# Edge convolution over 400,000 edges: per-chunk helpers in batches of 13, loops written out, the octet masked on VectorE

### What is the reference?

```python
h = relu(layernorm(x))
x_i, x_j = h[dst], h[src]
m = relu(concat([x_i, x_j - x_i]) @ W1 + b1) @ W2 + b2
out = segment_max(m, dst, num_segments=12500)
return x + where(isneginf(out), 0.0, out)
```

### Which lines change?

Source indices are loaded in batches of 13 chunks into 3 buffers (before: per chunk into 26 slots), and the waits on them are per batch. Flags (`keep`) are made on ScalarE for 13 chunks at once, with two buffers; keys are split, converted and the octets marked on VectorE for 13 chunks at once. The hardware loops over chunks (26 chunks an iteration, waits on register values) are written out on all engines. The octet is masked by one VectorE product, in place of eight ScalarE activations. The increment of `chunk_open`, on which nothing waits, goes. The counting semaphore `a_free` goes; loads of `a_fill` wait on `fill_step`. Picks beyond the last chunk are left out.

```diff
             # GpSimd
-            with pool.Fori(1, ITERS) as i:
-                for k in range(RING):
-                    pool.wait_ge(z_turned, (i * RING + k - RING + 1) * GROUPS)
-                    pool.wait_ge(src_loaded[k // 2], (i + 1) * 32)
-                    pool.sem_inc(chunk_open, 1)
-                    gather_chunk(k)
+            def gather_chunk(c, tiles=GATHERED, done=None):
+                q, j = divmod(c, BATCHED)
+                if j == 0:
+                    pool.wait_ge(src_loaded[q % SRC_RING], (q // SRC_RING + 1) * 16)
+                ...
+            for c in range(RING, CHUNKS + 1):
+                pool.wait_ge(z_turned, (c - RING + 1) * GROUPS)
+                gather_chunk(c)        # the tail: TAIL tiles
             # ScalarE
-            def mask(c, k):
-                act.wait_ge(picked, c + 1 + FREE)
-                act.wait_ge(octets_marked, c + 1 + FREE)
-                act.wait_ge(chosen, c + FREE)
-                for o in range(OCTET):
-                    last = nc.scalar.activation(masked[:, o, :], ps_g[:, k % 2, o * C:(o + 1) * C], ACT.Copy,
-                                                scale=octet_is[:, k % RING, o:o + 1])
-                last.then_inc(octet_masked, 1)
             def step(c, k, tiles=CHUNK):
-                if tiles == CHUNK:
-                    flags(c + FILL_AHEAD, k + FILL_AHEAD)
+                if (c + FLAGS_AHEAD) % BATCHED == 0 and c >= BATCHED - FLAGS_AHEAD:
+                    flags((c + FLAGS_AHEAD) // BATCHED)
                 ...
-                if tiles == CHUNK:
-                    mask(c + CHOOSE_AHEAD, k + CHOOSE_AHEAD)
             # VectorE
+            def split_keys(q):
+                half = q % 2
+                column = src_idx[:, q % SRC_RING, :, CHUNK - 1]
+                dve.wait_ge(src_loaded[q % SRC_RING], (q // SRC_RING + 1) * 16)
+                link(nc.vector.tensor_scalar(key_bits[:, 0, :], column, 3, None, ALU.logical_shift_right))
+                link(nc.vector.tensor_scalar(key_bits[:, 1, :], column, OCTET - 1, None, ALU.bitwise_and))
+                if q >= 2:
+                    dve.wait_ge(keys_spread, (q - 1) * BATCHED + FREE)
+                nc.vector.tensor_copy(key_octet[:, half, :, :], key_bits[:, :, :]).then_inc(keys_split, 1)
+                ...   # octet_is of 13 chunks in one is_equal
-            def choose(c, k):
+            def choose(c):
+                dve.wait_ge(picked, c + 1 + FREE)
+                nc.vector.tensor_tensor(masked[:, :, :], ps_g[:, c % 2, :].rearrange("p (o c) -> p o c", c=C),
+                                        octet_is[:, c % RING, :].rearrange("p (o c) -> p o c", c=1)
+                                        .to_broadcast((P, OCTET, C)), ALU.mult).then_inc(octet_masked, 1)
                 dve.wait_ge(octet_masked, c + 1 + FREE)
-                nc.vector.tensor_reduce(rows[:, k, W - C:W], masked[:, :, :].rearrange("p o c -> p c o"),
+                nc.vector.tensor_reduce(rows[:, c % RING, W - C:W], masked[:, :, :].rearrange("p o c -> p c o"),
                                         AX_X, ALU.add).then_inc(chosen, 1)
             # TensorE
-            with pe.Fori(0, ITERS) as i:
-                for k in range(RING):
-                    step(i * RING + k, k)
-            step(CHUNKS, 0, TAIL)
+            for c in range(CHUNKS):
+                step(c, c)
+            step(CHUNKS, CHUNKS, TAIL)
```

More of the change, by code:

```diff
@@ L61, in edge_conv @@
     GATHERED = CHUNK - 1
-    FILL_AHEAD = 3
+    BATCHED = 13
+    BATCHES = -(-(CHUNKS + 1) // BATCHED)
+    SRC_RING = 3
+    SPLIT_AHEAD, FLAGS_AHEAD = KEYS_AHEAD + 2, 4
+    assert RING == 2 * BATCHED and CHUNKS % BATCHED == 0
     PAGES_FIRST = PAGES // 2 + 1
@@ L85, in edge_conv @@
         zt = sb("zt", [P, GROUPS, 512])
-        src_idx = sb("src_idx", [P, RING, CHUNK], I32)
-        same = sb("same", [P, TILES + (FILL_AHEAD + 1) * CHUNK])
-        keep = sb("keep", [P, KEEP, 2, CHUNK])
+        src_idx = sb("src_idx", [P, SRC_RING, BATCHED, CHUNK], I32)
+        same = sb("same", [P, TILES])
+        keep = sb("keep", [P, 2, 2, BATCHED * CHUNK])
         dst_all = sb("dst_all", [P, TILES + 1], I32)
@@ L148, in edge_conv @@
         octets = sb("octets", [P, OCTET])
-        key_bits = sb("key_bits", [P, 2, 2], I32)
-        key_octet = sb("key_octet", [P, 2, 2])
+        key_bits = sb("key_bits", [P, 2, BATCHED], I32)
+        key_octet = sb("key_octet", [P, 2, 2, BATCHED])
         key_is = dst_all[:, 0:PAGES * P].bitcast(BF16).rearrange(
@@ L210, in edge_conv @@
         same_ready = sem("same_ready")
-        src_first = sem("src_first")
-        chunk_open = sem("chunk_open")
-        src_loaded = [sem(f"src_loaded{s}") for s in range(RING // 2)]
+        src_loaded = [sem(f"src_loaded{s}") for s in range(SRC_RING)]
         gathered = [sem(f"gathered{s}") for s in range(RING)]
         a_loaded = [sem(f"a_loaded{s}") for s in range(AE_RING)]
-        a_free = sem("a_free")
+        carry_set = sem("carry_set")
         keep_ready = sem("keep_ready")
@@ L245, in edge_conv @@
         chosen = sem("chosen")
-        bits_split = sem("bits_split")
-        bits_converted = sem("bits_converted")
+        keys_split = sem("keys_split")
         octet_masked = sem("octet_masked")
@@ L280, in _, with load_src @@
                              x_nodes[:, q * PJ:(q + 1) * PJ, :]).then_inc(x_loaded[q], 16)
-            sp.dma_start(src_idx[:, :, :].rearrange("p r k -> p (r k)"),
-                         src_lanes[:, 0:RING * CHUNK]).then_inc(src_first, 16)
+            def load_src(q):
+                tiles = min(BATCHED * CHUNK, TILES - q * BATCHED * CHUNK)
+                sp.dma_start(src_idx[:, q % SRC_RING, :, :].rearrange("p k t -> p (k t)")[:, 0:tiles],
+                             src_lanes[:, q * BATCHED * CHUNK:q * BATCHED * CHUNK + tiles]
+                             ).then_inc(src_loaded[q % SRC_RING], 16)
+            for q in range(SRC_RING):
+                load_src(q)
             sp.dma_start(dst_all[:, 1:], dst_lanes).then_inc(dst_loaded, 16)
@@ L322, in _ @@
                 load_page(g)
-            for k in range(RING // 2):
-                sp.sem_inc(src_loaded[k], 32)
             for half in range(2):
@@ L329, in _ @@
             sp.wait_ge(page_part, PAGES * PARTS)
[L330 to L337, removed]
-                for k in range(RING):
[L339 to L344, removed]
-            for k in range(RING):
[L346 to L358, removed]
+            for c in range(CHUNKS + 1):
+                if c % BATCHED == 1 and SRC_RING <= c // BATCHED + 2 < BATCHES:
+                    q = c // BATCHED + 2
+                    over = (q - SRC_RING) * BATCHED + BATCHED - 1
+                    sp.wait_ge(gathered[over % RING], (over // RING + 1) * 16 * GATHERED)
+                    sp.wait_ge(keys_split, q - SRC_RING + 1)
+                    load_src(q)
+                tiles = CHUNK if c < CHUNKS else TAIL
+                if c >= 1:
+                    sp.wait_ge(fill_step, (c - 1) * CHUNK + 1)
+                sp.dma_start(a_fill[:, c % AE_RING, 0:tiles * C],
+                             a_lanes[:, c * W:c * W + tiles * C]).then_inc(a_loaded[c % AE_RING], 16)
+            sp.wait_ge(picked, CHUNKS + FREE)
             sp.wait_ge(head_stored, 16)
@@ L389, in _ @@
                 pool.dma_start(w2_diag[h * C:(h + 1) * C, h, :], W2).then_inc(w2_loaded, 16)
-            def gather_chunk(slot, tiles=GATHERED, done=None):
+            def gather_chunk(c, tiles=GATHERED, done=None):
+                q, j = divmod(c, BATCHED)
+                if j == 0:
+                    pool.wait_ge(src_loaded[q % SRC_RING], (q // SRC_RING + 1) * 16)
                 for t in range(tiles):
                     nc.gpsimd.indirect_dma_start(
-                        out=rows[:, slot, t * C:(t + 1) * C], out_offset=None,
-                        in_=b_table, in_offset=at(src_idx[:, slot, :], t)).then_inc(done or gathered[slot], 16)
+                        out=rows[:, c % RING, t * C:(t + 1) * C], out_offset=None,
+                        in_=b_table, in_offset=at(src_idx[:, q % SRC_RING, j, :], t)).then_inc(done or gathered[c % RING], 16)
             def search(a, b):
@@ L431, in _ @@
             gather_chunk(RING - 1)
-            with pool.Fori(1, ITERS) as i:
-                for k in range(RING):
-                    pool.wait_ge(z_turned, (i * RING + k - RING + 1) * GROUPS)
-                    pool.wait_ge(src_loaded[k // 2], (i + 1) * 32)
-                    pool.sem_inc(chunk_open, 1)
-                    gather_chunk(k)
[L440 to L446, removed]
+            for c in range(RING, CHUNKS + 1):
+                pool.wait_ge(z_turned, (c - RING + 1) * GROUPS)
+                if c < CHUNKS:
+                    gather_chunk(c)
+                else:
+                    gather_chunk(c, TAIL, ends_gathered)
+            pool.wait_ge(state_stored[0], 16 * (CHUNKS // 2 + 1))
```

(166 more changed lines are left out.)

16 lines of the change are left out of this document (3 added, 13 removed).

### Where does the old version spend its time?

How to read it: one execution, slowest core, us unless ns; L and a number is a source line. 1 busy time by engine, 2 the same in 40 slices (tenths; PEclk the granted TensorE clock), 3 DMA queues, 4 the chain that set the end, 5 groups by cost and what they waited for, 6 DMA issues and landing times.

```text
span 5044.3 us, 58734 instructions
## 1 busy us (share of the span) xinstructions
PE 3240.3 (64%) x14598; PEld 1876.2 (37%) x14861; DVE 2493.6 (49%) x8363; ACT 1025.4 (20%) x4057; POOL 3109.6 (62%) x3186
## 2 busy tenths in 40 slices
PE   2100137777777777777777777777777777777970
PEld 2100014444444444444444444444444444444540
DVE  4100115555555555555555555555555555556871
ACT  4300212212122121221212222122221212212320
POOL 5777756666666666666666666666666666664017
PEclk8555558888888888888888888888888888888985
DMA  7866312222222222222222222222222222222222
GB/s 274 315 229 227 115 32 73 67 73 70 70 73 67 73 70 70 70 70 73 70 70 69 70 73 69 70 70 69 73 67 73 70 70 72 69 72 71 80 77 56
DMA packets 239614, 452.86 MB, mean 90 GB/s; under 512 B 94781, under 2 KB 95402, under 8 KB 238738
## 3 DMA queue, kind: packets, MB, share of 16 engines
q1 hardware_dynamic: 97663, 225.75, 14.2%
q0 software_dynamic: 103216, 117.29, 11.1%
q10 hardware_dynamic: 38362, 105.62, 5.4%
HBM read 230.84 MB, written 217.71 MB: 89 GB/s over the span
## 4 chain that ended last, share of the span: by engine, by line
another core or an unknown queue 41%; issue 28%; DVE 10%; ACT 9%; PE 7%; POOL 2%; ACTq 2%; DMA 1%; DVEq 1%; POOLq 0%; SPq 0%
ACT dst_all L549 5%; DVE state L911 4%; PE ps_g L676 4%; DVE a_fill L885 3%; PE ps_m L696 2%; POOL a_rows L456 2%; ACT zt L560 2%; ACTq L567 1%; DMA shared<-in_x_dram 1%; DVE rows L897 1%; ACT zt L474 1%; ACT keep L531 1%; PE ps_t L687 0%; ACT shared L501 0%
## 5 line engine op out<-in xcount | busy, mean ns | idle before, releaser
L393 POOL DMA_INDIRECT rows<-b_table,src_idx x2865 | 2785.5, 972 | 1523.6 <-issue 805.7
L676 PE MATMUL ps_g<-shared,dst_all 128*128 128x512 bf16 x9468 | 2318.6, 400 | 174.3 <-issue 170.5
L676 PEld LDWEIGHTS ps_g<-shared,dst_all 128*128 128x128 bf16 x9731 | 1011.1, 105 | 1329.5 <-issue 417.3
L696 PE MATMUL ps_m<-w_diag,zt 128*128 128x128 f32 x3126 | 707.8, 411 | 920.2 <-ACT zt L560 917.8
L696 PEld LDWEIGHTS ps_m<-w_diag,zt 128*128 128x128 f32 x3126 | 638.2, 308 | 1056.3 <-ACT zt L560 1049.8
L911 DVE SCALAR_TENSOR_TENSOR state<-state,keep,ps_m 128x64 f32<-128x64 f32 x3125 | 862.3, 276 | 202.5 <-PE ps_m L696 166.7
L885 DVE SCALAR_TENSOR_TENSOR a_fill<-a_fill,keep 128x64 f32<-128x64 f32 x3144 | 879.6, 280 | 53.1 <-DVE a_fill L885 41.6
L935 DVE TENSOR_TENSOR dst_all<-ps_s,page_keys 128x1664 bf16<-128x1664 f32 x132 | 249.6, 1891 | 816.0 <-remote 795.1
L935 DVE TENSOR_TENSOR dst_all<-ps_x,page_keys 128x1664 bf16<-128x1664 f32 x132 | 249.6, 1891 | 794.7 <-remote 774.7
L560 ACT ACTIVATE zt<-ps_t 128x512 f32<-128x512 f32 (+1 forms) x521 | 226.4, 486 | 1517.9 <-remote 1511.6
L549 ACT ACTIVATE dst_all<-ps_g,dst_all 128x64 f32<-128x64 f32 x2096 | 458.1, 347 | 33.2 <-DVE rows L944 33.2
(11 more groups left out here) (116 smaller groups left out, 877.0 us busy)
## 6 DMA issues: line engine op xcount, KB each, us to landing
a_edges<-state SPq DMA_DIRECT2D x80, 1250.0 KB
a_fill<-a_edges SPq DMA_DIRECT2D x260, 384.0 KB
states<-state ACTq DMA_DIRECT2D x260, 384.0 KB
rows<-b_table,src_idx POOLq DMA_INDIRECT x2865
src_idx<-in_src_dram SPq DMA_DIRECT2D x234, 6.0 KB
shared<-in_x_dram SPq DMA_DIRECT2D x5, 625.0 KB
b_table<-shared ACTq DMA_DIRECT2D x5, 625.0 KB
a_table<-a_rows SPq DMA_DIRECT2D x1, 3125.0 KB
```

The costliest lines, as they stand in the source:

```text
L393: nc.gpsimd.indirect_dma_start(out=rows[:, slot, t * C:(t + 1) * C], out_offset=None, in_=b_table, in_offset=at(src_idx[:, slot, :], t)).t ...
L676: last = nc.tensor.matmul(ps_g[:, half, :], key_is[:, half, g, :], table[:, g, t, :], start=(g, t) == (0, 0), stop=g == PAGES - 1)
L696: last = nc.tensor.matmul(ps_m[:, g, a * C:(a + m) * C], zt[0:m * C, g, a * C:a * C + P], w2_pair[0:m * C, 0:m * C], start=True, stop=True)
```

### What were the times without the change?

| | us |
|---|---|
| median of 3 runs | 5047.05 (5042.66 to 5049.33) |
| the profiled execution, its own time | 5046.15 |
| its span | 5044.3 |
| GpSimd busy | 3109.6 (62%) |
| TensorE matmul busy | 3240.3 (64%) |
| VectorE busy | 2493.6 (49%) |
| ScalarE busy | 1025.4 (20%) |

### What was predicted before the run?

The prediction took the per-chunk lockstep of GpSimd's gathers and pause to bound the kernel; 5047 us less 47 us from 235 pauses gave 5000 us, the last 25 chunks staying within 10 us; range 4800 to 5075 us.

### What happened to the run time?

New time over old: 0.9762, so faster.

| | before | after |
|---|---|---|
| median of 4 runs | 5044.85 us (5039.43 to 5049.33) | 4922.93 us (4912.56 to 4938.52) |
| ratio, 95% interval | | 0.9762 [0.9740, 0.9783] |
| span of the profiled execution | 5044.3 us | 4920.7 us |
| end of the last gather of `b_table` rows | 4633.3 us | 4510.1 us |
| from there to the end of the span | 411.0 us | 410.6 us |

The kernel became 122 us faster (2.4%), and the last two lines of the table say where: all of it was won before the last gather.

A forecast was written before the change was run, and what follows sets the result against it.

The forecast's parts named there:

- The bound: Chunk stretch: the engines go in lockstep, 16.6 us per chunk, 11 gathers taking 13.7 us and a GpSimd pause of 2.9 us.
- The work moved between ScalarE and VectorE: Per chunk, masks, conversion and flag passes leave ScalarE, VectorE gains a product; fits in 6.4 us of waiting, shortens nothing.
- the nearest row: Profile row used to size VectorE's new 128x512 product: the add over 512 columns, 0.557 us.
- The pause: GpSimd's 2.9 us stand between chunks' gathers: some 0.2 us per chunk expected back, 235 x 0.2 = 47 us.
- The other side: Slower case: VectorE's new product waits for the gathers' end, adding 4.6 us per chunk, 6130 us; held unlikely (slower: 0.20).

### Why was the prediction right about the place and wrong about the size?

**The bound: right.** The prediction read the chunk stretch as a lockstep: 11 gathers on GpSimd, 13.7 us with their gaps, and then a pause in which ScalarE's relu and VectorE's key match are also let go. The trace after shows the same 13.7 us of gathers, and the time behind the last gather is 410.6 us against 411.0. One detail holds only in part: between 2000 and 2997 us 15 of the key match's 57 long waits in the kernel before, and 42 of 57 in the kernel after, ended while gathers were still being issued. The measured time shows nothing of it.

**The work moved between ScalarE and VectorE: right, it was worth nothing measurable.** The prediction held that eight masks, a conversion and two flag passes less on ScalarE, and one product more on VectorE, lie in waits of over 6 us per chunk. With all of that left as before, and only GpSimd's loop written out without its increment, so that the first gather carried the wait for TensorE, the kernel took 0.9782 [0.9765, 0.9798] of the time of the kernel before; with the whole change it took 0.9762 [0.9740, 0.9783]. The product took 0.68 us, not the 0.56 us of the nearest row, and nothing came of that.

**The pause: the step that failed.** The prediction gave GpSimd's pause of 2.9 us an estimated gain of 0.2 us per chunk, from a wait for source indices, a semaphore increment and the loop's register work that fall away, and so 235 x 0.2 = 47 us. No row stood behind the 0.2 us. The pause fell by 0.55 us, 235 x 0.55 = 129 us; 122 us were measured. The trace before held the number, had the pause been cut at the relu, which waits for the transposes of the same chunk: 2.08 us until TensorE's increment came, 0.82 us from there to the first gather, and gathers that follow each other need 0.30 us. So some 0.5 us of the pause were GpSimd's own start and could be won; the rest was not GpSimd's.

**What the 0.55 us are: not what the prediction named.** Not the loop: written out by itself on GpSimd it left the kernel at 5044.4 us against 5042.36. Hardly the increment's own cost: without it, but with the wait still in an instruction of its own, the kernel gained only 9 us. Not the wait for indices: with it in an instruction of its own, ahead of a gather that carried the wait for TensorE, the step from relu to gather was 0.28 us. **The main cause of the 122 us is that the wait for TensorE's transposes moved from a semaphore instruction ahead of the gathers onto the first gather**, which then starts 0.27 us after the transposes are signalled and not 0.82 us. Putting one increment back between wait and gather cost all of it (5053.5 us); moving the wait onto the gather in the kernel before, with its loop written out and the increment gone, gave 107 us of 5018. The prediction listed the increment among the things that fall away, but not that its going lets the gather carry the wait; that the time went the way of the forecast is in part luck.

The Trainium skill, "Perfetto Trace Analysis", section "Identifying Dependency Chains", says that an instruction with waits on several engines may get semaphore instructions with the further waits ahead of it. The traces agree, and add what it costs: 0.55 us where the wait that ends last is in that instruction, while the step from relu to gather stays at 0.28 us where it is the wait that ended early. The same page of the Trainium skill, section "DMA Instruction — SWDGE (GPSIMD)", has an instruction pushed into a wait queue before its semaphores are satisfied, and the sequencer free for the next one. That fits what the trace shows: where the gather carried the wait for TensorE, the semaphore instruction ahead of it was done 12.7 us before it, while gathers of the chunk before were still being issued; where that wait stood in the semaphore instruction, the gather started 0.73 us behind it.

**The other side: it did not come.** The prediction's price for a new product that waits for the end of the gathers was 6130 us. In the trace the product has 0.0 us of idle time ahead of it.

### What carries over to other kernels?

Where an engine's round is closed by a wait and then a burst of DMA issues, look in the trace at which instruction carries the wait that ends last. In these runs a gather carried the wait that stood first in the source, and only if no increment stood between it and the gather; so that wait went first, and the one that was long satisfied went behind it in the source and into the semaphore instruction. Split a pause at another engine that waits for the same semaphore: of what lies behind that point a part is the engine's own and can be won (here 0.5 of 0.82 us); what lies ahead of it (here 2.08 us) is not won by this engine's instructions. Work taken from an engine that waits 6 us a round was worth nothing measurable here.

### What did the runs show of the hardware?

Increments of TensorE are recorded late while GpSimd issues gathers. In the kernel before, six transposes end at 2209.86 us by the trace, and the relu that needs the first four of them starts at 2217.80. It is the increments that come late and not the transposes. The record of semaphore updates has a chunk's two increments 0.04 us apart (2217.78 and 2217.82), in every chunk of this kernel between 1.0 and 4.5 ms, where the transposes they stand for end 0.22 us apart. Behind the last gather, in the kernel after, the increments too are 0.22 us apart (4620.07 and 4620.28), and the second is recorded 0.01 us after the transposes' end:

```profile
4619.45 0.82 PE L654 MATMUL ps_t<-ident,rows 128*128 128x128 f32 x6
```

When they come hangs on the gathers: in the kernel before, all 216 relus between 1.0 and 4.6 ms start 1.74 to 2.45 us after a chunk's last gather, and when the round became 0.55 us shorter, this distance stayed (2.06 and 2.07 us in the median). But increments are not simply held until the gathers are over. VectorE's key match waits for other increments of TensorE, and in the kernel after it started at 2217.59 us, during a gather that ran from 2217.41 to 2218.35:

```profile
2217.59 1.89 DVE L909 TENSOR_TENSOR dst_all<-ps_s,page_keys 128x1664 bf16<-128x1664 f32 x1 [3.48 <-remote]
```

With a wait put into the middle of the gathers, the relu no longer kept one distance: of 60 that had waited over 1 us and started behind such a pause, 11 came 1.7 to 2.5 us after its last gather. The 2.08 us are part of the round of 16 us, beside 13.7 us of gathers; once the gathers are over, a chunk takes 10.0 us (transposes at 4619.45 and 4629.49 us in the kernel after). Early in a burst the increments can come in time: in the pause shown of the kernel before the maxima start 1.95 us after the burst's first gather, and the trace names the products with W2 as what let them go:

```profile
2220.57 0.28 DVE L911 SCALAR_TENSOR_TENSOR state<-state,keep,ps_m 128x64 f32<-128x64 f32 x1 [1.89 <-PE ps_m L696]
```

The cause is open.
